# Cross attention by chunks of queries, with two self attention units as side work

### Which function is being tuned?

```python
# self attention, one head of 128
sim = jnp.einsum('bqh,bkh->bqk', jnp.cos(theta_q), jnp.cos(theta_k)) + jnp.einsum('bqh,bkh->bqk', jnp.sin(theta_q), jnp.sin(theta_k))
weights = jax.nn.softmax(sim / math.sqrt(HEAD_DIM), axis=-1)
out = jnp.einsum('bqk,bkh->bqh', weights, V)
x = x + jnp.einsum('bqh,dh->bqd', out, Wo) + bo
...
# cross attention, 16 heads of 16, on the layer norm of x
q = (x @ Wq + bq).reshape(B, N, NUM_HEADS, HEAD_DIM)
k = (y @ Wk + bk).reshape(B, M, NUM_HEADS, HEAD_DIM)
v = (y @ Wv + bv).reshape(B, M, NUM_HEADS, HEAD_DIM)
scores = jnp.einsum('bnhd,bmhd->bhnm', q, k) * scale
attn = jax.nn.softmax(scores, axis=-1)
out = jnp.einsum('bhnm,bmhd->bnhd', attn, v).reshape(B, N, IMAGE_DIM)
```

### What does the change do?

The order of the cross attention becomes chunk outer, group inner, so that it can begin when the first chunk of queries is there. Self unit 0 stays as it was, unit 1 runs ahead of the cross attention (the lead), units 2 and 3 and the tails of units 1, 2 and 3 are cut into items and placed by a table in the 208 steps. Every item but the value matmuls takes one of two PSUM banks in turn and one semaphore for each bank. The cross scores keep two pairs of banks in place of three; the turn of a cross unit's output uses the side banks too. All keys are loaded at once, the queries chunk by chunk. Half of the expert weights w1 is loaded behind the cross attention. Tiles in SBUF are placed anew.

```diff
+JOBS = ("ss", "den", "wo", "turn", "q", "ct")
+def work_order():
+    scores = lambda s, i: [("ss", s, 2 * i), ("ss", s, 2 * i + 1)]
+    tail = lambda s: ([("den", s, 0)], [("wo", s, 0), ("wo", s, 1)], [("turn", s, 0), ("turn", s, 1)], [("q", s, 0), ("q", s, 1)])
+    lead, parts = [], dict(zip((0, 2, 4, 5), tail(0)))
+    for i in range(S_PAIRS):
+        lead += scores(1, i) + [("sv", 1, i - 1) if i else ("sv", 0, S_PAIRS - 1)] + parts.get(i, [])
+    lead.append(("sv", 1, S_PAIRS - 1))
+    steps = [[] for _ in range(STEPS + 2)]
+    for s, at in ((1, (0, 3, 6, 8)), (2, (60, 68, 72, 74)), (3, (120, 123, 127, 129))):
+        for k, part in zip(at, tail(s)):
+            steps[k] += part
+    for j in range(2 * S_PAIRS):
+        s, i = 2 + j // S_PAIRS, j % S_PAIRS
+        k = 2 + 15 * j // 2
+        for back, item in zip((0, 2, 5), scores(s, i) + [("sv", s, i)]):
+            steps[k + back].append(item)
+    for u in range(NQ * NG - 1):
+        steps[MT * (u + 1) + 4].append(("ct", u, 0))
...
# SyncE: keys at once, queries by chunks
+            sp.wait_ge(k_stored, 48)
+            sp.wait_ge(v_evac, MT)
+            for later, (h0, h1) in enumerate(((0, HP), (HP, 2 * NG))):
                 for r in range(4):
                     for e in range(2):
-                        q_stack(0, r, e, u * QC, QC, st_q0)
...
+                        sp.dma_start(kst[rows_of(r, e), h0:h1, 0:M], heads(k_parts, r, e, h0, h1)).then_inc(st_k[later], 16)
+            for c in range(NQ):
+                chunk = slice(c * QC, c * QC + QC)
+                sp.wait_ge(q_split, c + 1)
...
+                sp.wait_ge(q_stored, 48 * (c + 2))
+                if c >= 2:
+                    sp.wait_ge(c_mm, 2 * MT * NG * (c - 1))
                 for r in range(4):
                     for e in range(2):
...
+                        sp.dma_start(qst[c % 2][rows_of(r, e)], heads(q_parts, r, e, 0, 2 * NG)[:, :, chunk]).then_inc(st_q[c], 16)
...
# TensorE
+            def side(item):
+                kind, s, part = item
+                if kind == "sv":
+                    self_values(s, part)
+                    return
+                n, b = number[item], side_bank(item)
+                if n >= 2:
+                    pe.wait_ge(side_read[n % 2], n // 2)
+                if kind == "ss":
+                    mm = self_scores(b, s, part)
...
+                mm.then_inc(side_made[n % 2], 1)
...
+            def c_scores(k, hf):
+                u, t, c, g = unit(k)
+                n, i = P if t < MT - 1 else MLAST, 2 * k + hf
...
+                if i >= 2:
+                    pe.wait_ge(c_exp, i - 1)
                 for e in range(2):
                     half = slice(e * SW, (e + 1) * SW)
-                    mm = pe.matmul(bank(2 * (i % 3) + e, QC, n), kst[g][half, hf, t * P:t * P + n], qst[g][half, hf, qc * QC:qc * QC + QC],
+                    mm = pe.matmul(bank(2 * hf + e, QC, n), kst[half, HP * g + hf, t * P:t * P + n], qst[c % 2][half, HP * g + hf, :],
                                    start=True, stop=True, tile_position=(e * SW, 0))
                 mm.then_inc(c_mm, 1)
...
+            for k in range(STEPS + 2):
+                if k < STEPS:
+                    c_scores(k, 0)
+                if k >= 2:
+                    c_values(k - 2)
+                if k < STEPS:
+                    c_scores(k, 1)
+                for item in steps[k]:
+                    side(item)
+            side(("ct", NQ * NG - 1, 0))
...
# ScalarE
+            for k in range(STEPS):
+                exp_cross(k, 0)
+                if k:
+                    for item in steps[k - 1]:
+                        side(item)
+                exp_cross(k, 1)
```

More of the change, by code:

```diff
@@ L45 @@
 NB_TAIL = [[b] for b in range(NB_LOOP, NB)]
+STEPS = MT * NG * NQ
 KCH = [(0, 400), (400, 400), (800, 400), (1200, 401)]
@@ L62 @@
 PI_IN = 3.14159250
-TAIL_LINKS = 33
 LEAST_RECIPROCAL = 1e-30
+JOBS = ("ss", "den", "wo", "turn", "q", "ct")
[17 more added lines that the diff above has]
+        steps[MT * (u + 1) + 4].append(("ct", u, 0))
+    number, n = {}, 0
+    for items in [lead] + steps:
+        for item in items:
+            if item[0] in JOBS:
+                number[item] = n
+                n += 1
+    number[("ct", NQ * NG - 1, 0)] = n
+    return lead, steps, number
 class Chain:
@@ new lines, in layer @@
+        k_hl = arena[:, 2 * M:4 * M].bitcast(F16).rearrange("p (j c m) -> p j c m", j=2, c=KD)
+        kst = arena[:, 0:4 * MP].bitcast(F16).rearrange("p (h m) -> p h m", h=2 * NG)
+        P0 = 4 * MP
+        p_x = [arena[:, P0 + 1024 * i:P0 + 1024 * i + 1024] for i in range(6)]
+        th, tn = ([arena[:, P0 + c:P0 + c + 1024].rearrange("p (w n) -> p w n", w=2) for c in places] for places in ((0, 1024), (2048, 3072)))
+        turns = arena[:, P0 + 4096:P0 + 4608]
+        bo_b = arena[:, P0 + 4608:P0 + 4864]
@@ new lines, in layer @@
+        wk_x = arena[0:YC, P0 + 4864:P0 + 5376].rearrange("p (c n) -> p c n", c=2)
+        wv_x = arena[0:YC, P0 + 5376:P0 + 5888].rearrange("p (c n) -> p c n", c=2)
+        acc = arena[:, P0 + 6144:P0 + 7168]
+        acc1 = arena[:, P0 + 7168:P0 + 7680]
+        rden = arena[:, P0 + 7680:P0 + 8192]
+        aT = arena[:, P0 + 8192:P0 + 8704]
+        w2_x = arena[:, 15360:16384].rearrange("p (f n) -> p f n", f=NF1)
+        sc_hi = [w1e[:, 4096 * w:4096 * w + 2048].bitcast(F16).rearrange("p (c t) -> p c t", c=2) for w in range(2)]
@@ new lines, in layer @@
+        sc_lo = [w1e[:, 4096 * w + 2048:4096 * w + 4096].bitcast(BF16).rearrange("p (c t) -> p c t", c=2) for w in range(2)]
+        v_s = w1e[:, 8192:10240].rearrange("p (t n) -> p t n", t=NT)
+        wo_s = w1e[:, 10240:10496]
+        wq_x = w1e[:, 10496:11008].rearrange("p (c n) -> p c n", c=KD)
+        xn1 = w1e[:, 11008:15104].rearrange("p (t n) -> p t n", n=D)
+        qst = [w1e[:, 11008 + 2048 * b:11008 + 2048 * b + 2048].bitcast(F16).rearrange("p (h n) -> p h n", h=2 * NG) for b in range(2)]
@@ L166, in layer @@
         xT = [duo[:, 4096 + 1024 * b:5120 + 1024 * b].rearrange("p (k t) -> p k t", k=KD) for b in range(2)]
[L169 to L194, removed]
+        xn2 = duo[:, 5120:6144].rearrange("p (t n) -> p t n", t=TPC)
+        qf = duo[:, 5120:6144].rearrange("p (c n) -> p c n", c=KD)
+        q_hl = duo[:, 4096:5120].bitcast(F16).rearrange("p (j c n) -> p j c n", j=2, c=KD)
         gp = pbuf[:, :, :].rearrange("p a n -> p (a n)")[:, 0:M]
@@ L297, in layer, with made, read, side_bank @@
         block = ctx.enter_context(nc.Block())
-        DEN, WO, TURN, QUERIES = (0,), (3, 4), (8, 9), (10, 11)
         down_bank = (7, 4)
+        SIDE, O_CROSS, O_SELF = 4, 6, 7
+        y_banks = (5, 6, 4)
+        lead, steps, number = work_order()
+        def made(item):
+            return side_made[number[item] % 2], number[item] // 2 + 1
+        def read(item):
+            return side_read[number[item] % 2], number[item] // 2 + 1
+        def side_bank(item):
+            return SIDE + number[item] % 2
+        def unit(k):
+            return k // MT, k % MT, k // (MT * NG), k // MT % NG
         BQ, PH, WL, BV = 0, 1, 2, 4
@@ L322, in _, with heads @@
                     sp.dma_start(wqkv, a["wqkv"].rearrange("w (c p) n -> p w c n", c=KD)).then_inc(ld_wqkv, 16)
[L324 to L340, removed]
+            def heads(parts, r, e, h0, h1):
+                return parts[(PARTS_K if parts is k_parts else PARTS_Q)[r]].rearrange("(h e d) m -> e d h m", e=2, d=DH)[e][:, h0:h1]
@@ new lines, in _ @@
+            for c in range(NQ):
+                chunk = slice(c * QC, c * QC + QC)
+                sp.wait_ge(q_split, c + 1)
+                for j in range(2):
+                    sp.dma_start(q_parts[j, :, chunk].rearrange("(c p) t -> p c t", c=KD), q_hl[:, j]).then_inc(q_stored, 16)
+                sp.dma_start(q_whole[:, chunk].rearrange("(c p) t -> p c t", c=KD), qf).then_inc(q_stored, 16)
+                sp.wait_ge(q_stored, 48 * (c + 2))
+                if c >= 2:
+                    sp.wait_ge(c_mm, 2 * MT * NG * (c - 1))
@@ L550, in cross_keys @@
                 for y in range(2):
-                    mm = pe.matmul(bank(5 + i % 3, mn), wk_x[:, y, c * P:c * P + P], yT[:, y, m0:m0 + mn], start=(y == 0), stop=(y == 1))
+                    mm = pe.matmul(bank(y_banks[i % 3], mn), wk_x[:, y, c * P:c * P + P], yT[:, y, m0:m0 + mn], start=(y == 0), stop=(y == 1))
                 mm.then_inc(k_proj, 1)
@@ L560, in cross_values @@
                 for y in range(2):
-                    mm = pe.matmul(bank(5 + t % 3, D, n), yT[:, y, t * P:t * P + n], wv_x[:, y, :], start=(y == 0), stop=(y == 1))
+                    mm = pe.matmul(bank(y_banks[t % 3], D, n), yT[:, y, t * P:t * P + n], wv_x[:, y, :], start=(y == 0), stop=(y == 1))
                 mm.then_inc(v_proj, 1)
[L565 to L569, removed]
+            PASSES = [(k_, q_, c) for k_, q_ in ((sc_hi, sc_hi), (sc_hi, sc_lo), (sc_lo, sc_hi)) for c in range(2)]
```

(163 more changed lines are left out.)

332 lines of the change are left out of this document (76 added, 256 removed).

### What does the profiler show before the change?

The page is one execution under the profiler, slowest core; times in us unless marked ns, Lnnn a source line. Parts: engine busy times, 40 slices in busy tenths (PEclk is TensorE's granted clock), DMA queues, the critical chain, the costliest instruction groups (busy, mean ns, idle before and its releaser), DMA issues. The chain is left out here.

```text
span 917.0 us, 13802 instructions
## 1 busy us (share of the span) xinstructions
PE 819.6 (89%) x4844; PEld 396.8 (43%) x4845; DVE 292.4 (32%) x786; ACT 557.9 (61%) x793; POOL 119.4 (13%) x99
## 2 busy tenths in 40 slices
PE   2898999999899999999999999997999649999995
PEld 1453644444321111111111111112567539999995
DVE  5845345747431000000000000001144663333332
ACT  1686322222589999999999999996222113333332
POOL 0236450000030000000000000000000022333332
PEclk9998999999999999999999999998899669999998
DMA  9000050110107705900000000000921321111110
GB/s 250 13 0 1 0 171 9 57 37 21 54 4 134 89 1 217 231 2 1 1 1 1 1 1 1 1 1 2 320 82 57 110 75 35 48 51 55 55 47 21
DMA packets 31164, 51.73 MB, mean 56 GB/s; under 512 B 3596, under 2 KB 23184, under 8 KB 30992
## 3 DMA queue, kind: packets, MB, share of 16 engines
q1 hardware_dynamic: 24768, 35.37, 14.4%
q0 software_dynamic: 3664, 12.23, 4.4%
q10 hardware_dynamic: 2688, 3.51, 1.4%
HBM read 37.33 MB, written 14.42 MB: 56 GB/s over the span
## 5 line engine op out<-in xcount | busy, mean ns | idle before, releaser
L1097 ACT ACTIVATE pbuf<-psum 128x1024 f32<-128x1024 f32 x384 | 357.6, 1081 | 4.9 <-PE psum L716 4.3
L716 PE MATMUL psum<-pbuf,vbuf 128*17 128x512 f32 x1536 | 202.1, 598 | 7.1 <-DVE arena L1386 3.1
L703 PE MATMUL psum<-arena 64*128 64x512 f16 (+1 forms) x624 | 114.8, 387 | 16.5 <-ACT duo L1097 4.0
L1175 ACT ACTIVATE pbuf<-psum,duo 128x128 f32<-128x128 f32 x176 | 47.9, 383 | 102.3 <-PE psum L913 102.3
L703 PEld LDWEIGHTS psum<-arena 64*128 64x128 f16 (+1 forms) x624 | 29.3, 94 | 184.4 <-ACT pbuf L1097 162.2
L575 PE MATMUL psum<-arena 128*128 (+2 forms) x384 | 92.3, 392 | 8.1 <-POOL arena L416 7.4
L1019 ACT ACTIVATE pbuf<-psum 128x1024 f32<-128x1024 f32 x32 | 32.8, 1024 | 92.8 <-PE psum L575 92.7
L913 PEld LDWEIGHTS psum<-vbuf,duo 128*128 128x128 f32 x704 | 83.1, 194 | 1.0
L913 PE MATMUL psum<-vbuf,duo 128*128 128x128 f32 x704 | 83.3, 277 | 0.0
L1386 DVE COPY arena<-psum 128x512 f32<-128x512 f32 x12 | 8.3, 692 | 218.2 <-PE psum L716 218.2
L923 PE MATMUL psum<-arena,pbuf 128*128 x336 | 76.0, 379 | 0.0
(11 more groups left out here) (224 smaller groups left out, 798.9 us busy)
## 6 DMA issues: line engine op xcount, KB each, us to landing
w1e<-in_w SPq DMA_DIRECT2D x2, 4096.0 KB, 21.9
arena<-in_w SPq DMA_DIRECT2D x8, 1024.0 KB, 11.5
arena<-q_parts SPq DMA_DIRECT2D x24, 128.0 KB, 14.3
arena<-k_parts SPq DMA_DIRECT2D x24, 100.1 KB, 14.0
res<-in_x SPq DMA_DIRECT2D x4, 512.0 KB, 15.1
q_parts<-w1e SPq DMA_DIRECT2D x8, 256.0 KB, 2.4
q_whole<-arena SPq DMA_DIRECT2D x4, 512.0 KB, 3.4
x_rows<-pbuf SPq DMA_DIRECT2D x4, 512.0 KB, 3.0
```

The lines of the kernel that those rows point to most:

```text
L703: mm = pe.matmul(bank(2 * (i % 3) + e, QC, n), kst[g][half, hf, t * P:t * P + n], qst[g][half, hf, qc * QC:qc * QC + QC], start=True, stop ...
L716: mm = pe.matmul(psum[32 * h:32 * h + VW, 6, :], vx[0:n, t, hh * VW:(hh + 1) * VW], p_slot(2 * t + h // 2)[0:n, (h % 2) * QC:(h % 2) * QC ...
L1097: act.activation(p_slot(i)[0:n, :], psum[0:n, pair:pair + 2, :].rearrange("p b n -> p (b n)"), ACT.Exp, scale=SCORE).then_inc(c_exp, 1)
L1175: ins = act.activation(hT[j][:, f, :], psum[:, 2 * j + f // 4, (f % 4) * P:(f % 4) * P + P], ACT.Gelu, bias=b1b[j][:, f:f + 1])
```

### What were the times without the change?

| what | value |
|---|---|
| time, median of 3 | 916.69 us (914.7 to 916.71) |
| the profiled execution, its own time | 919.14 us |
| its span | 917.0 us |
| TensorE busy | 819.6 us (89%) |
| ScalarE busy | 557.9 us (61%) |
| VectorE busy | 292.4 us (32%) |
| granted TensorE clock, mean | 0.966 |

### What was predicted before the run?

TensorE was taken to bound self attention and ScalarE cross attention. Savings of 82.7 and 3 us against costs of 61, 15, 5, 3 and 6 us gave +4 us; it predicted 921 us, range 890 to 936.

### Did it help?

New time over old: 1.0232, so slower.

The changed kernel takes 937.61 us (median of 4 runs, 933.66 to 939.63) where the kernel before takes 916.05 us: a ratio of 1.0232, 95% interval 1.0192 to 1.0272. It is slower by 21.6 us. The profiled execution has a span of 937.9 us and a mean granted clock of 0.960.

The account below looks back on a forecast made before the run.

Parts of the forecast that it names:

- What bounds each phase: TensorE sets the pace in self attention, 4.22 us a pair of key tiles; ScalarE in cross attention, 1.86 us a step.
- Little of the slack can be filled: Cross steps have 0.3 us of TensorE slack each; 16 spread pairs still cost 61 us, about 3.8 us a pair.
- Its reason: In cross attention, an item of 1.28 to 1.7 us stretches its step to 3.0 to 3.2 us; next steps cannot recover.
- Two pairs of banks: Cross scores on two pairs of banks instead of three: plain steps cost 0.04 us more each, 3 us in all.
- The start: Cross attention waits for the first query chunk; its store, issue and landing expose about 6 us.
- The hand-over: Between self and cross attention, the old hand-over of about 3 us goes away.
- The tails: Two self unit tails moved into the cross steps cost their old 15 us, about 7.6 us each in series.
- The two bounds of the slack: Cross attention: some 50 us would go if every step's slack were filled, 31 us if half.

### Why was the prediction right or wrong?

The main cause of the slowdown is that the spreading takes away more than it brings, in two places that the runs separate. The two PSUM banks for the side work come out of the cross scores: with self units 2 and 3 put back in series ahead of the cross attention, two pairs of score banks took 929.1 us and three pairs 912.1 us, 17.0 us by the medians and 14.2 us in the cross attention itself. And the cross attention now starts into a wait: with three pairs of unit 2 put ahead of it, so that TensorE has work meanwhile, the kernel took 925.1 us in place of 937.6, 12.5 us (10.0 us by the traces). Spreading itself won back only 0.3 us (traces) to 4.0 us (medians, 925.1 against 929.1 us, with runs that overlap). These are differences between neighbours in one chain of kernels, so that 912.1 + 17.0 - 4.0 + 12.5 comes to 937.6 us by construction. Two things stay open: no run spreads side work over three pairs of banks, so what the banks cost in the very steps that carry it is not shown; and the run on three pairs also sends the last tail and the turns through another bank. The rest of the change, the order by chunks of queries above all, costs nothing: the 912.1 us are 0.9962 (0.9937 to 0.9987) of the kernel before.

- What bounds each phase: right. TensorE fills the self units; ScalarE paced the old cross attention, 114.95 of 115 us busy.
- "Little of the slack can be filled": right in size. I put a pair at 3.8 us in the steps against 4.22 in series. Measured, 7.5 steps with a pair and half a turn take 17.7 us (35.36 / 2), which is 3.7 us over 7.5 steps of 1.86, the base that I used. An item's step was to be 3.0 to 3.2 us; a step with a self score item was 3.12 us.
- Its reason was wrong, and the size is in part luck. I held that an item larger than a step's slack is lost because later steps cannot make it up. The step behind an item takes 1.52 us in place of 1.83, so they do make up part: a score item (the six score matmuls of one self key tile) costs 0.92 us over two steps (3.12 + 1.52 - 2 x 1.86), less than the 1.1 to 1.3 that I had for any item, and that leaves 1.9 us for the value item (a pair's value matmuls) with its share of the turn, more than I had. Nor is the size of an item what matters: with the same work cut into pieces of 0.54 us a pair cost 3.6 us, about as much as whole, and a step with a score piece took 2.17 us without a gap on TensorE. (That kernel took 945.3 us; by its trace the rise lies in the tails, where TensorE waited 9.0 us for VectorE's copies of cross outputs, 3.3 us in the changed kernel.) What limits the gain is TensorE's own time: in the stretch with side work it was busy for 119.90 of 125 us, and each break between kinds of matmuls costs it, two score groups 0.64 us apart in place of 0.54 together.
- Two pairs of banks: priced too low, and the price not seen as one of the spreading. I charged 0.04 us to plain steps only, 3 us. The last full units of the changed kernel took 24.68 us where the kernel before started a unit's exponentials every 23.9 us (464.38 - 440.46), 0.06 us a step; with all steps plain the two pairs cost 14.2 us in the cross attention. Of the 1.0 us a unit that two pairs cost against three, 0.28 us is a wait that the view shows once a unit, behind the turn; the rest lies spread over the exponentials, 0.938 us each against 0.912.
- The start: the step that failed, the term that was most mis-sized. "Store, issue and landing expose about 6 us": measured 13.05 us of idle TensorE, and the granted clock at 0.50 behind it, so that values took 1.91 us in place of 1.05 for the next steps. I had priced the store as in the old kernel, where SyncE waited 2.8 us for it. Here 3.2 MB of keys were put into the same queue ahead of it, and the wait was 9.7 us; with three quarters of the keys issued behind the queries the load went out 3.4 us behind the store instead of 10.2, TensorE waited 7.5 us, near my 6, and the kernel took 928.3 us. The Trainium skill, "DMA: Bandwidth & Descriptors", section "Queues, rings and completion order", says that each DMA engine takes the descriptors of SyncE's queue in ring order; the waits fit that, 9.7 us behind the keys against 2.8 us, though no run tells the order in the queue from the load on the DMA engines, which the keys kept full (share 1.03 to 1.05).
- The hand-over of 3 us between the phases that I took off was not there to win. In the kernel before, TensorE was busy for 82.70 of 82.70 us through self units 2 and 3, up to 242.5 us, and the first cross exponential started at 242.95.
- The tails: two moved tails were to cost their old 15 us, 7.6 each. In the changed kernel the two cross units that hold the middle tail took 32.65 and 38.49 us, from first exponential to first exponential, where units with pairs alone took 29.8 to 31.9; that puts this tail at about 9.4 us, an estimate. So what a pair wins over series, 0.5 us, the tails give back in part.
- The two bounds of the slack do not follow from the rows: "some 50 us" if all were filled and 31 us if half. At 0.3 us a step, 130 steps with side work hold 39 us, and half of that is 20.

By size: 21.6 us measured against 4 forecast. About 7 us of the miss are the wait (13 against 6), 3 us the hand-over. From the first to the last cross exponential the changed kernel took 481.9 us (656.81 - 174.94) where my terms on the old 390.8 us gave 390.8 + 61 + 15 + 5 + 3 = 474.8: 7 us more, the tails above all and the steps at half clock behind the wait. The direction held; the range ended at 936, 1.6 us short of the time.

### What carries over to other kernels?

Before work is spread into another engine's slack, price what its buffers are taken from: two PSUM banks for side work made the score pipeline one pair shallower, and that alone cost about 14 us here, more than the spreading won. Ask also whose queue the moved work joins: a tail's layer norm ahead of a copy on VectorE held TensorE up for 5.13 us in one kernel here. Read the slack of TensorE from a dense stretch with the groups in their new order, since groups that stood together take longer when something is put between them. When a phase is moved forward, its first loads move onto the path: see what stands ahead of them in the same DMA queue, and leave TensorE work for the wait.

### What did the runs show of the hardware?

- The key load kept the DMA engines full (share 1.03 to 1.05) at only 115 to 123 GB/s; its transfers are rows of 3,202 bytes into 16 partitions each. In the kernel before, the stretch of the query store (163 to 166 us) reached 311 GB/s at a share of 0.87.
- TensorE was idle from about 161.2 us; the granted clock was 1.00 up to 165 us, 0.60 in the mean from 165 to 169 us and 0.50, the lower level of 1.2 GHz, until it worked again at 174.2 us. Eight value matmuls then took 1.91 us, and 1.05 us at 184 us. The Trainium skill, "TensorE: Matmul & The Clock Gate", Part 1, names the same two levels, 1.2 and 2.4 GHz, for an idle and a busy engine; the trace agrees. In the kernel with three pairs moved into the lead the clock stayed at 1.00.
- The same passage of the program ran at half clock in some executions and not in others: from 84 to 90 us the granted clock was 0.50 in the changed kernel and 1.00 in the one with three pairs in the lead, and the kernel before had 0.53 there. It moves what follows by up to 5 us (the first chunk's store was issued at 153.73 us in the one and at 148.79 in the other).
- Two score matmul groups of the cross attention took 0.54 us next to each other and 0.32 us each apart; two self score matmuls alone took 0.54 us, six 1.41 us.
- Two pairs of score banks with four exponential slots, in the kernel before, cost 118 us (1034.0 against 915.9 us): ScalarE then waited 0.58 us a step for the values two steps back. With six slots two pairs cost 14.2 us in the cross attention.
